# Row vectors and four matrix parts issued behind the last maxima transfer of the first attention

## What was changed

The function that issued the rest of the loads is split. Behind the keys of `a0` only part 3 is issued. Behind the maxima DMA of group 3 of `a0` (step `a0n3`), SyncE issues the row vectors and `FC2B`, then parts 4, 2, 5 and 6. What is loaded, and what every engine computes, stays as it was.

```diff
@@ -756,10 +756,8 @@
                     for i in range(1, FIRST_PARTS):
                         load_mats(i)
 
-                def load_rest(st):
-
-                    for i in range(FIRST_PARTS, len(MATS)):
-                        load_mats(i)
+                def load_rows():
+
                     sp.dma_start(ROW[:, :], rows.partition_broadcast(128)).then_inc(rows_loaded, 16)
                     sp.dma_start(FC2B[:, :], fc2_bias).then_inc(rows_loaded, 16)
 
@@ -817,7 +815,11 @@
                     if st.kind in kinds:
                         kinds[st.kind](st)
                     if st.name == "a0k":
-                        load_rest(st)
+                        load_mats(3)
+                    if st.name == f"a0n{GROUPS - 1}":
+                        load_rows()
+                        for i in (4, 2, 5, 6):
+                            load_mats(i)
                     for e in EXPERTS_AFTER.get(st.name, ()):
                         sp.dma_start(EXPERT[:, :, e, :], expert_mats[:, :, e, :]).then_inc(experts_loaded, 16)
                 sp.wait_ge(stored, 16)
```

## The computation

```python
# layer 0: masked self-attention, cross-attention, feed-forward (16 heads of 8)
a = _mha(x, x, wq_s, bq_s, wk_s, bk_s, wv_s, bv_s, wo_s, bo_s, mask0)     # softmax over the keys
x = _layernorm(x + a, ln1_g, ln1_b)
x = _layernorm(x + _mha(x, ctx, ..., mask1), ln2_g, ln2_b)
x = _layernorm(x + relu(x @ ff1_w + ff1_b) @ ff2_w + ff2_b, ln3_g, ln3_b)
# layer 1: causal self-attention, cross-attention with counted lengths, feed-forward
# layer 2: linear attention: an encoder on ctx + ctx, then a decoder on x
# layer 3: self-attention, cross-attention, mixture of 8 experts (two chosen for each token)
```

## Baseline

| what | value |
|---|---|
| time before, median of 3 runs | 304.32 us (303.36 to 305.8) |
| the profiled execution's own time; span of its slowest core (core 0) | 305.23 us; 303.4 us |
| spans of the cores | 298.4 to 303.4 us |
| busy share of core 0: TensorE, VectorE, ScalarE, GpSimd | 81%, 56%, 40%, 16% |
| bytes over the span | 13.15 MB, mean 43 GB/s |
| sizes: `ROW`; parts 2, 3, 4, 5, 6; `SQ<-MT` | 1796 KB; 512, 704, 512, 768, 516 KB; 4 KB each |
| first addition of a row vector (line 1477), on GpSimd | starts at 36.52 us, behind 10.17 us of waiting for the DMAs; lasts 0.72 us |
| TensorE busy from 28.1 to 36.5 us, core 0; core 2 | 0.02 us; 3.14 us |

### One profiled run, no edit

The page is one execution under the profiler, slowest core; times in us unless marked ns, Lnnn a source line. Parts: engine busy times, 40 slices in busy tenths (PEclk is TensorE's granted clock), DMA queues, the critical chain, the costliest instruction groups (busy, mean ns, idle before and its releaser), DMA issues. The chain is left out here.

```text
span 303.4 us, 5168 instructions; the slowest of 8 cores (298.4 to 303.4 us)
## 1 busy us (share of the span) xinstructions
PE 246.3 (81%) x1770; PEld 151.5 (50%) x1785; DVE 168.4 (56%) x588; ACT 121.9 (40%) x252; POOL 48.8 (16%) x123
## 2 busy tenths in 40 slices
PE   5886198789799799766987787968997799889995
PEld 2453054455445487434543454535543355377885
DVE  5796015896342885679955465248933784332111
ACT  5554051446433456132571212214671247344451
POOL 7711000311033010111102411120201010000000
PEclk9999669999999999999999999988999779999999
DMA  6169500140000240004000000001400100000000
GB/s 144 43 173 297 202 0 19 34 142 3 2 22 4 46 147 3 0 21 149 3 18 9 2 0 1 0 2 44 150 1 0 28 0 4 0 0 2 0 2 17
DMA packets 10209, 13.15 MB, mean 43 GB/s; under 512 B 1104, under 2 KB 7368, under 8 KB 10056
## 3 DMA queue, kind: packets, MB, share of 16 engines
q1 hardware_dynamic: 10040, 12.79, 14.8%
q10 hardware_dynamic: 144, 0.04, 0.1%
HBM read 10.27 MB, written 0.13 MB: 34 GB/s over the span
## 5 line engine op out<-in xcount | busy, mean ns | idle before, releaser
L1328 ACT ACTIVATE P<-ST 128x512 f32<-128x512 f32 (+1 forms) x96 | 51.9, 583 | 37.4 <-PE ST L1048 17.6
L847 PE MATMUL SA<-max_pick,identb 128*128 128x512 bf16 x145 | 36.8, 379 | 0.5
L1779 DVE TENSOR_REDUCE NEG<-SA 128x2 f32<-128x512 f32 x48 | 29.6, 679 | 1.7 <-PE SA L1002 1.6
L1451 POOL TENSOR_TENSOR RS<-MV,minus_half 128x2 f32<-128x2 f32 x15 | 10.6, 705 | 115.4 <-DVE MV L1601 115.4
L1085 PE MATMUL W<-P,V 128*32 128x256 f32 (+1 forms) x384 | 25.7, 386 | 1.7 <-ACT P L1328 0.9
L1784 DVE COPY OG<-W 128x256 f32<-128x256 f32 x24 | 10.2, 424 | 29.2 <-PE W L1085 29.2
L1030 PE MATMUL ST<-SQ,SK 128*128 128x256 bf16 x96 | 17.6, 281 | 9.1 <-DMA SQ<-MT 8.5
L1775 DVE CUSTOM_DVE_ANT_0 HB<-SA,mask_q 128x256 f32<-128x256 f32 x64 | 22.5, 421 | 1.3 <-PE SA L1002 1.3
L1002 PE MATMUL SA<-PK,PQ 128*128 128x256 bf16 (+1 forms) x96 | 17.2, 279 | 5.9 <-DVE NEG L1779 2.6
L1379 ACT ACTIVATE HB<-ST,COL 128x256 f32<-128x256 f32 x32 | 15.0, 474 | 16.1 <-PE ST L1207 16.1
L1306 ACT ACTIVATE PQ<-W,ones_row 64x512 bf16<-64x512 f32 x20 | 13.6, 682 | 19.4 <-PE W L946 19.2
(11 more groups left out here) (255 smaller groups left out, 432.8 us busy)
## 6 DMA issues: line engine op xcount, KB each, us to landing
EXPERT<-in_expert_mats SPq DMA_DIRECT2D x8, 512.0 KB, 4.6
ROW<-in_rows SPq DMA_DIRECT2D x1, 1796.0 KB
SQ<-Q SPq DMA_DIRECT2D x36, 32.0 KB
MAT<-in_mats SPq DMA_DIRECT2D x2, 512.0 KB, 6.7
MAT<-in_mats SPq DMA_DIRECT2D x1, 768.0 KB, 11.6
MAT<-in_mats SPq DMA_DIRECT2D x1, 704.0 KB, 6.9
SK<-K SPq DMA_DIRECT2D x18, 32.0 KB
MAT<-in_mats SPq DMA_DIRECT2D x1, 516.0 KB, 11.9
```

What stands on the lines that cost most here:

```text
L847: pe.matmul(SA[0][:, :], identb[:, :], max_pick[:, :, :].rearrange("p j c -> p (j c)"), start=True, stop=True)
L1328: act.activation(P[:, *probs(st.g, st.k, 0, used)], ST[n % EXP_BANKS][:, 0:used], ACT.Exp, scale=ATTN_SCALE).then_inc(sem["prob"], 1)
L1451: pool.tensor_tensor(RS[s][:, :], MV[s][:, :, 1], minus_half[:, :], ALU.pow) \
L1779: ins = dve.tensor_reduce(dst, tile, AX.X, ALU.max)
```

## Expected

It took SyncE's queue as the bound: 8.46 us of waiting, less perhaps half a microsecond, plus about 2.4 us of clock gives core 0 about 10.4 us. The slowest core gains 9 to 10 us: 294.8 us, range 291.8 to 298.

## Timing with the edit

Run time went down by 2.9%.

The changed kernel takes 296.27 us, median of its runs (294.6 to 300.33), beside 305.06 us for the kernel before (303.36 to 309.25). The ratio is 0.9712, with a 95% interval from 0.9629 to 0.9795: faster, by about 8.8 us. One run of each kernel was in a slower state of the chip; the medians include it, the ratio does not.

A forecast was written before the change was run, and what follows sets the result against it.

The forecast's parts named there:

- The gap: TensorE's 8.46 us wait at 28.1 us on core 0, for the 4 KB maxima transfer, goes off the path.
- The half microsecond taken off for the small transfer's own latency: Perhaps half a microsecond of the maxima transfer's latency, an estimate, stays out of the 8.46 us gained on core 0.
- The queue: SyncE's queue bounds the kernel where the change acts: the maxima transfer, issued at 25.53 us, sits behind 4.8 MB.
- The clock: After the idle stretch the clock is at half for about 6 us; avoiding most of that gives about 2.4 us.
- The row vectors: Issued at about 29.4 us, they land near 38 us, a microsecond or two before use near 40.5 us.
- The way to no gain that was named: Row vectors land with the four parts: 46 us, kernel about 300 us; only under 200 GB/s 304.5 us or more.
- The slowest core: Other cores' gaps were some 2 to 3 us shorter, so the new kernel's slowest core gains 9 to 10 us.

## Review

### Why the prediction was right, and where its steps missed

The outcome was forecast: 294.8 us with a range of 291.8 to 298 us, and 296.27 us came. The main cause is the one named. Two 4 KB transfers of maxima, which the scores of the last two head groups need, were issued with 4.9 MB of weights (4812 KB, which the prediction gave as 4.8 MB) issued ahead of them and landed only when those were nearly through. TensorE waited 5.3 to 8.5 us for them over the cores and went on at a granted clock of 0.50 to 0.84 from 36 to 42 us. With 0.7 MB ahead, no core waits, TensorE's first score with the stacked queries starts at 28.7 instead of 35.4 us on the mean of the cores, and the first projection's addition comes at 40.5 instead of 49.1 us. All of that reaches the end: from the addition to the end it is 252.2 us, and was 251.8 us.

- **The gap.** Right, and it follows the bytes. With only the row vectors moved (3.1 MB left ahead) the kernel took 296.9 us and waited 0.4 to 1.6 us on seven cores; with only the four parts moved (2.6 MB left ahead) it took 296.58 us and did not wait. Either half of the change gives the gain within what the runs resolve. The half microsecond taken off for the small transfer's own latency had no row behind it, and it did not show: in the changed kernel the first transfer's packets are through by 27.1 us on core 0, up to 1.5 us behind the issue at 25.58 us, but TensorE is busy until the score starts at 28.01 us without any wait. So core 0 had its addition 11.0 us earlier, where 10.4 us were reckoned.
- **The queue.** The prediction named SyncE's queue as the bound. That step failed. With the two transfers alone on ScalarE's queue, and everything else as before, the wait was still 4.3 to 6.4 us and the kernel took 303.11 us. Of the 9.0 us from the first issue to the score on core 0 (25.18 to 34.17 us), some 5 us passed before a packet of them ran, with SyncE's transfers keeping the 16 DMA engines busy from 25 to 30 us, and the rest while their packets ran among SyncE's. The forecast came true all the same, because the change takes the bytes away for either queue. The Trainium skill, page "DMA: Bandwidth & Descriptors", section "Issuing engines are not separate DMA queues", says that transfers started by different engines run on the same 16 DMA engines and interleave there. The wait that stayed agrees with this, and so do the 20 packets of ScalarE's queue that ran among 94 of SyncE's from 30 to 34 us. With the transfers on ScalarE's queue and the parts issued one by one, each when the one before had landed, the wait was 1.4 us or less; the DMA engines were then only half busy, so it is not shown whether the issued bytes or the busy engines count, nor what holds the first packet back.
- **The clock.** The prediction gave it 2.4 us on core 0. From the first score to the addition, core 0 took 14.4 us before and 12.0 us after, which is 2.4 us. On the mean of the cores the stretch shrank by 1.9 us, from 13.7 to 11.8 us. With the wait left in place and filled with matmuls, the granted clock stayed at 1.00, the stretch took 11.6 us, 2.1 us less than before, and the kernel took 302.97 us. So some 2 of the 8.6 us are the clock's, and the larger share is the wait. In the kernel before, on core 0, the granted clock was 0.50 (1.2 of 2.4 GHz) from 36 to 42 us, behind the idle stretch, and 0.96 from 42 to 50 us, after TensorE had been busy for 5.42 of these 6 us:

```profile
42.00:50.00 8.00, 6.74 (x57) 3.45 (x57) 3.21 (x13) 3.48 (x7) 0.00 (x0) 0.96 0.01 2
```

The Trainium skill, page "TensorE: Matmul & The Clock Gate", Part 1 (the clock gate), says that the throttled clock is the default and that activity releases it. The trace agrees with it.

- **The row vectors.** The prediction let them arrive near 38 us, a microsecond or two ahead of use. Its own terms, the issue at 29.4 us and 6.7 us of transfer, make 36.1 us; no row gives the other 2 us. The margin was too wide for half of the cores. Their first addition starts at 36.2 to 41.4 us, 6.8 to 9.8 us behind their issue, and on cores 0, 3, 5 and 7 the projection's addition waits for it, 0.3 to 0.4 us longer than the product alone would have it. Core 2 lost 0.4 us in another way: while GpSimd made that addition, a VectorE step ahead of the projection (`RC<-RC,row_nan`) took 0.57 us, against 0.17 us on core 0. The way to no gain that was named, late row vectors, is real: in the run with the parts issued one by one they went out only at 36.7 us (core 0), the addition waited 4.4 to 8.5 us over the cores and the kernel took 304.38 us. The four parts behind them were in time: no core waits for one.
- **The slowest core.** The prediction's 9 to 10 us rested on each core gaining what its own gap held, with gaps 2 to 3 us shorter than core 0's; they were 0.9 to 3.2 us shorter. That 8.8 us came so near is in part luck, as other things went into it. In the profiled execution cores 3, 5 and 7 came late before the change even acts: they waited 1.4 to 1.6 us for an earlier transfer of stacked queries, the granted clock was 0.66 from 19 to 24 us, and they issued their maxima 1.8 to 2.4 us later than core 0. Core 2 had the same in the kernel before. Those transfers are issued at the same place in both kernels, and one or two cores came late in the same way in three of the other runs and none in two, so it looks like chance of the execution; that was not tested.

The wait on core 3, as the waits of the changed kernel show it, and the clock behind it, beside core 1:

```profile
PE SA L1004 <- DMA SQ<-Q: 1.4, 1, 1.4
...
19.00:24.00 5.00, 4.84 (x23) 2.70 (x24) 3.14 (x18) 1.64 (x4) 0.43 (x2) 0.66 0.39 122
...
19.00:24.00 5.00, 4.96 (x38) 3.20 (x36) 5.00 (x29) 3.42 (x7) 0.86 (x4) 1.00 0.05 20
```

### What to carry to other kernels

In this kernel a small transfer on the critical path paid for the bytes that had been issued before it: with 1.84 MB of row vectors more ahead of it, its reader started 6.45 us later, and a queue of its own took off only 1.5 us of that on the mean. Hold back bulk loads that nobody needs yet until the small transfers are issued, and then send first what is used first. Look for the slack of each moved load at its first reader on every core: here the row vectors had 1.6 to 2.6 us on four cores and came too late on the other four, by 0.3 to 0.4 us.

### What the runs showed of the hardware that was not expected

- A 4 KB transfer alone on ScalarE's queue was there about 9 us after its issue (25.18 to 34.17 us on core 0), with 4.9 MB issued ahead on SyncE's queue. None of its packets ran in the first 4.8 us of these; in the changed kernel, with 0.7 MB issued ahead, such a transfer's packets were through at most 1.5 us behind its issue.
- On one queue a later 4 KB transfer was complete at 28.09 us (core 7, only the four parts moved), before the 1.84 MB and the bias ahead of it had released GpSimd, at 29.70 us.
- In the changed kernel a wait of 1.4 to 1.6 us near 18 us was followed by a granted clock of 0.66 on three cores; a wait of 1.60 us at 28 us, in the run with only the row vectors moved, left it at 1.00. The length of the wait alone does not tell.
